# A two-layer token mixer on one core: four VectorE operations moved to ScalarE and GpSimd, the row loop written out, the issue timetables redrawn

### What does this kernel compute?

```
xn = layernorm(x)
x  = x + attention0(xn) * silu(experts(xn))        # 16 heads of 8; one of 8 experts for each token
xn = layernorm(x)
s  = window_and_latent_attention(xn)               # 16 local heads, 8 latent heads, gates
g  = two_layers(xn)                                # below, twice
out = x + s * silu(g)

layer(x):                                          # for each of two layers
    h = shift_token(x)
    q, k, v = split(h @ wqkv);  q, k normalised, scaled, rotated
    x = x + local_attention(q, k, v) @ wo          # 8 heads of 64, windows of 64
    h = layernorm(shift_token(x)) * lg + lb        # "feed-forward rows' scale"
    a, g = split(h @ w1 + b1)
    x = x + (a * gelu(g)) @ w2 + b2                # b2 is "the second product's offset"
```

### What was edited?

1. `xnT_f = fnT * lg + lb` becomes one ScalarE `Identity` activation with a scale and a bias per partition, in `feed_scalar` ahead of the Gelus; VectorE's L1736 goes.
2. The two `kT_b` writes become two ScalarE activations with a `picks` scale, behind the two of the queries; VectorE's L1316 goes.
3. `x_f + b2` is issued by GpSimd right behind its power in `feed_gpsimd`, with a semaphore `f_bias`; VectorE's L1748 goes, and its L1746 waits for `f_bias` and signals `f_x` itself.
4. The loop over rows 2 to 14 is a Python loop: thirteen copies of the iteration stand in the program with constant addresses.
5. All timetables have new numbers.

```diff
-A_TIMES = ((14, 15, 106, 113), (0.5, 2.7, 101.3, 102.4))
-B_TIMES = ((0, 1, 4, 5, 17, 25), (121.6, 126, 135.3, 142, 166, 185))
-H_TIMES = ((0, 30), (122.1, 194.3))
+A_TIMES = ((14, 15, 106, 113), (3.2, 3.7, 102.3, 103.4))
+B_TIMES = ((0, 1, 4, 5, 17, 25), (121.6, 126, 135.3, 142, 166, 182.7))
+H_TIMES = ((0, 30), (124.6, 193.9))
...
-        plan_b = [(1, "bxnT", ["act"]), (2, "q", ["act"]), (2.2, "k", ["dve"]), ...
+        plan_b = [(1, "bxnT", ["act"]), (2, "q", ["act"]), (2.2, "k", ["act"]), ...
...
-            half += [..., (feed_slot(l, 9), ("fnT", l), ["dve"])]
+            half += [..., (feed_slot(l, 9), ("fnT", l), ["act"])]
...
                 bring("q", qT_b[:, m, :], last=(m == 1), scale=picks[:, m:m + 1])
+            for m in range(2):
+                yield 2.2 + 0.1 * m
+                bring("k", kT_b[:, m, WIN:WIN + T], last=(m == 1), scale=picks[:, 2 + m:3 + m])
...
-            for m in range(2):
-                yield 2.2 + 0.1 * m
-                last = nc.vector.tensor_scalar(kT_b[:, m, WIN:WIN + T], bk.full(dve, "k")[:], picks[:, 2 + m:3 + m], None, ALU.mult)
-            last.then_inc(emptied, 1)
...
             nc.gpsimd.tensor_tensor(rs_f[:, 1, :], rs_f[:, 0, :], minus_half[:, 0:NT], ALU.pow).then_inc(f_rstd[l], 1)
+            nc.gpsimd.tensor_tensor(x_f[:], x_f[:], b2_s[:, l, :].unsqueeze(1).to_broadcast([P, NT, E]), ALU.add)\
+                .then_inc(f_bias[l], 1)
...
             shifted(("fx", l))
+            yield feed_slot(l, 10)
+            bring(("fnT", l), xnT_f[:], ACT.Identity, scale=lng_s[:, l:l + 1], bias=lnb_s[:, l:l + 1])
...
-            yield feed_slot(l, 10)
-            nc.vector.tensor_scalar(xnT_f[:], fk.full(dve, ("fnT", l))[:], lng_s[:, l:l + 1], lnb_s[:, l:l + 1],
-                                    ALU.mult, ALU.add).then_inc(emptied, 1)
...
             dve.wait_ge(f_w2[l], len(HC))
-            link(nc.vector.tensor_tensor(x_f[:].rearrange(flat), acc_b[:], x_f[:].rearrange(flat), ALU.add))
-            yield feed_slot(l, 20)
-            nc.vector.tensor_tensor(x_f[:], x_f[:], b2_s[:, l, :].unsqueeze(1).to_broadcast([P, NT, E]), ALU.add)\
-                .then_inc(f_x[l], 1)
+            dve.wait_ge(f_bias[l], 1)
+            nc.vector.tensor_tensor(x_f[:].rearrange(flat), acc_b[:], x_f[:].rearrange(flat), ALU.add).then_inc(f_x[l], 1)
...
-        with nc.Fori(2, B - 1) as b:
+        for b in range(2, B - 1):
             iteration(tiles(b), bass.ds(b + 1, 1), bass.ds(b - 1, 1), bass.ds(b - 2, 1))
```

More of the change, by code:

```diff
@@ L58 @@
 A_GROUP = (15, 37, 60, 84)
-A_TIMES = ((14, 15, 106, 113), (0.5, 2.7, 101.3, 102.4))
-B_TIMES = ((0, 1, 4, 5, 17, 25), (121.6, 126, 135.3, 142, 166, 185))
-H_TIMES = ((0, 30), (122.1, 194.3))
+A_TIMES = ((14, 15, 106, 113), (3.2, 3.7, 102.3, 103.4))
+B_TIMES = ((0, 1, 4, 5, 17, 25), (121.6, 126, 135.3, 142, 166, 182.7))
+H_TIMES = ((0, 30), (124.6, 193.9))
 FEED = ((0, 180), (0, 296))
 F_AT = {"sync": FEED, "gpsimd": FEED,
-        "tensor": ((1, 4.3, 4.6, 6.42, 8.55, 10.2, 11, 11.5, 11.8, 12.1, 13, 20.1, 21, 27.2, 29, 35.2, 37, 40, 42,
[7 rows of a table removed]
-        "scalar": ((1, 6.17, 8.55, 11.2, 12.3, 12.4, 20.4, 27, 27.2, 40, 42.6, 47, 60.8, 65.2, 68.5, 88.5, 90.2, 90.6,
[4 rows of a table removed]
-        "vector": ((4, 6.55, 7.1, 8.8, 12.5, 14, 22, 25.2, 26, 28.5, 29, 30, 34, 38.2, 39, 77, 79, 83, 87, 95, 101,
[4 rows of a table removed]
+        "tensor": ((1, 4.3, 4.6, 6.42, 8.65, 9.15, 9.55, 9.65, 11, 11.2, 11.8, 13, 19.5, 19.8, 20.1, 21, 27.2, 29,
[7 rows of a table added]
+        "scalar": ((1, 6.17, 8.3, 8.55, 9.05, 11.5, 12.5, 20.3, 20.4, 27, 27.2, 40, 42.6, 56.4, 60.8, 65.2, 68.5, 78,
[4 rows of a table added]
+        "vector": ((4, 6.55, 7.1, 9.3, 9.8, 10.72, 13.4, 13.6, 17, 18, 22, 26, 28, 29, 29.5, 30, 34, 38.2, 39, 48.7,
[6 rows of a table added]
 B_AT = 5
@@ L747, in mixer_kernel @@
         f_wo, f_mid = sem("f_wo"), sem("f_mid")
-        f_x, f_w2 = ([sem(f"{n}{l}") for l in range(DEPTH)] for n in ("f_x", "f_w2"))
+        f_x, f_w2, f_bias = ([sem(f"{n}{l}") for l in range(DEPTH)] for n in ("f_x", "f_w2", "f_bias"))
         f_tanh, f_out, f_stored = sem("f_tanh"), sem("f_out"), sem("f_stored")
@@ L767, in mixer_kernel @@
         plan_a += [(A_PROJ, "otokT", ["act"]), (A_PROJ + 2, "proj", ["dve"])]
-        plan_b = [(1, "bxnT", ["act"]), (2, "q", ["act"]), (2.2, "k", ["dve"]), (2.4, "gq", ["act"]), (2.6, "gkv", ["dve"]),
+        plan_b = [(1, "bxnT", ["act"]), (2, "q", ["act"]), (2.2, "k", ["act"]), (2.4, "gq", ["act"]), (2.6, "gkv", ["dve"]),
                   (3, ("bv", 0), ["act", "dve"]), (3.2, ("bv", 1), ["act", "dve"]), (3.4, "gates", ["act"])]
@@ L793, in mixer_kernel @@
                     plan_x += [(at + 2 + 0.3 * h, ("fav", l, n - 1, h), ["dve"]) for h in range(2)]
-            half += [(feed_slot(l, 1), ("fx", l), ["act"]), (feed_slot(l, 2.5), ("fback", l), ["dve"]), (feed_slot(l, 9), ("fnT", l), ["dve"])]
+            half += [(feed_slot(l, 1), ("fx", l), ["act"]), (feed_slot(l, 2.5), ("fback", l), ["dve"]), (feed_slot(l, 9), ("fnT", l), ["act"])]
             for c in range(len(HC)):
@@ L1168, in window_scores @@
                 if u == LH // 2:
-                    pe.wait_ge(*bk.brought("k", "dve"))
+                    pe.wait_ge(*bk.brought("k", "act"))
                 i, tp = divmod((u - LH // 2) // 2, 2)
@@ L1540, in feed_tensor @@
                 if c == 0:
-                    pe.wait_ge(*fk.brought(("fnT", l), "dve"))
+                    pe.wait_ge(*fk.brought(("fnT", l), "act"))
                 for product, col in (("fg", HID + c0), ("fa", c0)):
```

### Where does the old version spend its time?

One profiled execution on the slowest core, in us unless ns is written; L12 is line 12 of the kernel. 1 busy time (PEld: TensorE's weight loads), 2 busy tenths in 40 slices (PEclk: granted clock), 3 DMA queues, 4 the chain that ended last, 5 costly groups with the idle time before them and its releaser, 6 DMA issues. The chain is left out here.

```text
span 4495.2 us, 98331 instructions
## 1 busy us (share of the span) xinstructions
PE 3680.2 (82%) x41816; PEld 2066.2 (46%) x41816; DVE 2793.5 (62%) x5577; ACT 2120.2 (47%) x3710; POOL 734.5 (16%) x383
## 2 busy tenths in 40 slices
PE   5487788888888888888888887888888888888866
PEld 3067445453444545353444445453544444453543
DVE  7221567676666666676666666676676666676644
ACT  1252354545555454545555454545555454545533
POOL 2311012111111111111111111111111111111111
PEclk8589699898989899898999999998989898998978
DMA  5134101010100001010100001010101001010000
GB/s 161 60 106 151 32 19 26 21 27 24 26 19 19 19 23 25 21 27 24 26 19 24 14 24 25 21 27 23 26 21 29 19 11 27 19 27 23 4 10 3
DMA packets 130813, 140.56 MB, mean 31 GB/s; under 512 B 18004, under 2 KB 112702, under 8 KB 129854
## 3 DMA queue, kind: packets, MB, share of 16 engines
q1 hardware_dynamic: 120656, 105.16, 8.7%
q0 software_dynamic: 9712, 28.85, 2.1%
HBM read 81.27 MB, written 35.39 MB: 26 GB/s over the span
## 5 line engine op out<-in xcount | busy, mean ns | idle before, releaser
L1006 ACT ACTIVATE prob_a<-bank 128x512 f32<-128x512 f32 x1024 | 586.3, 599 | 613.7 <-PE bank L951 589.6
L1061 DVE TENSOR_REDUCE nmax_a<-bank 128x1 f32<-128x512 f32 x768 | 513.7, 688 | 467.7 <-PE bank L922 379.2
L1404 POOL TENSOR_TENSOR rn<-ss,minus_half 128x16 f32<-128x16 f32 x128 | 489.8, 3826 | 1273.4 <-DVE ss L1678 1273.4
L951 PE MATMUL bank<-Qst_a,Kst_a 74*128 74x512 bf16 x1024 | 416.7, 427 | 118.4 <-DVE nmax_a L1061 106.1
L1563 ACT ACTIVATE area<-bank 128x512 f32<-128x512 f32 x640 | 349.5, 601 | 292.5 <-PE bank L1455 225.1
L938 PE MATMUL bank<-prob_a,V_a 128*9 128x512 f32 x2048 | 322.4, 707 | 54.8 <-ACT prob_a L1006 52.1
L922 PE MATMUL bank<-Kst_a,Qst_a 72*128 72x512 bf16 x768 | 338.7, 441 | 31.3 <-ACT prob_a L1006 15.2
L1681 DVE TENSOR_TENSOR prob_f<-area,rotf 128x1024 f32<-128x1024 f32 x256 | 307.9, 1225 | 1.0
L1455 PE MATMUL bank<-wqkv_s,hT 128*128 128x512 f32 x384 | 218.7, 693 | 83.2 <-issue 72.1
L951 PEld LDWEIGHTS bank<-Qst_a,Kst_a 74*128 74x128 bf16 x1024 | 99.0, 100 | 347.5 <-DVE nmax_a L1061 235.0
L1667 DVE TENSOR_REDUCE nmax_f<-bank 128x4 f32<-128x512 f32 x256 | 166.9, 684 | 103.4 <-PE bank L1438 101.3
(11 more groups left out here) (291 smaller groups left out, 7214.0 us busy)
## 6 DMA issues: line engine op xcount, KB each, us to landing
Qst_a<-dq_a SPq DMA_DIRECT2D x192, 96.0 KB
Kst_a<-dk_a SPq DMA_DIRECT2D x192, 96.0 KB
dq_a<-prob_a SPq DMA_DIRECT2D x80, 128.0 KB, 2.4
dk_a<-prob_a SPq DMA_DIRECT2D x48, 128.0 KB, 2.4
area<-xs_d SPq DMA_DIRECT2D x39, 128.0 KB, 4.4
ys_d<-otok_f SPq DMA_DIRECT2D x39, 128.0 KB, 1.8
x_a<-in_x_in SPq DMA_DIRECT2D x16, 256.0 KB, 3.3
xs_d<-prob_f SPq DMA_DIRECT2D x4, 1024.0 KB, 9.2
```

Of the source, the lines that this page charges most:

```text
L951: nc.tensor.matmul(bk.take(pe, s)[:], Kst_a[:, g % RING, j, k * P:(k + 1) * P], Qst_a[:, g % RING, j, :], start=True, stop=True).then_inc( ...
L1006: nc.scalar.activation(dst, bk.full(act, product)[0:rows, :], func, **kw).then_inc(a_emptied["act"], 1)
L1061: nc.vector.tensor_reduce(out=nmax_a[:, g, t, j:j + 1], in_=bk.full(dve, f)[:], op=ALU.max, axis=AX.X, negate=True).then_inc(emptied, 1)
L1404: nc.gpsimd.tensor_tensor(rn[:, t % 2], ss[:, t % 2], minus_half[:], ALU.pow).then_inc(f_root, 1)
```

### What were the times without the change?

| | before |
|---|---|
| median of three runs | 4513.63 us |
| the profiled execution: its own time | 4496.99 us |
| the profiled execution: span from first to last instruction | 4495.2 us |
| mean granted TensorE clock | 0.883 |
| PE / DVE / ACT / POOL busy, share of the span | 82% / 62% / 47% / 16% |

### Did it help?

Change in run time: -3.4%.

| | before | after |
|---|---|---|
| median, run beside each other (8 runs each) | 4508.10 us | 4358.94 us (4346.65 to 4366.47) |
| ratio, 95% interval | 1 | 0.9661 [0.9643, 0.9679] |
| span of the profiled execution | 4495.2 us | 4352.8 us |
| mean granted TensorE clock | 0.883 | 0.909 |

What follows compares the result with a forecast made beforehand. No engine is near full, so the stage decides: TensorE beside A and last, VectorE in the 50 us after the hand-over. 43 + 18 + 20 + 3 = 84 us off 4497.0 gives 4413, with the runs' 16.6 offset 4430 us; range 4350 to 4505.

Steps and rivals of the forecast that it cites:

- The loop's edge: TensorE's branch back at the loop's end, 3.58 us on the path at twelve jumps: 43 us saved.
- the edge gives little: Rival: clock and waits behind the loop's edge take the 3.6 us back; 4466 us, chance 0.10.
- The hand-over: From A to B: b2 added beforehand makes layer 0's x_f ready earlier; 1.3 us in 15 iterations, 20 us saved.
- xnT_f on ScalarE: Between fnT and the first products: 0.81 us of VectorE becomes about 0.69 on ScalarE, before the Gelu table load; zero.
- The tables: Layer 0 later beside A may bare its chain, spread w2 products help the start; net 0, 30 us both ways.
- the tables pay too: Rival: the hand-over gives its full 3.3 us and the iteration's start 2 us; 4370 us, chance 0.14.
- The keys: Key writes leave VectorE where it is the bound after the hand-over: 1.2 us in 15 rows, 18 us saved.
- GpSimd's addition: b2's addition behind the power, between 0.69 and 14.6 us long, taken as hidden under 12.7 us of cover.
- only the moves cost: Rival: by the page, each GpSimd addition holds VectorE up for its own length, 34 us; 4464 us, chance 0.02.
- The last two iterations: Without A or B as cover, removed additions and the xnT_f exchange count in full, three feeds: some 3 us saved.
- the join at A's end: Slower rival: layer 0 issued later leaves its 7.7 us chain to fnT bare; 4546 us, chance 0.10.
- the marks that were to show it: First product after some 2.5 us, window to x_f near 143, x_f wait 1 to 2, VectorE 4.4 us less.

Runs made afterwards that it cites:

- e1: The kernel before with its loop over rows 2 to 14 written out and nothing else; ratio 0.9867 to the kernel before.
- e10: The changed kernel with layer 0's b2 alone back in a second VectorE addition at the feed's end; ratio 0.9776 to the kernel before.
- e4: The changed kernel with the old timetables throughout, moves and written-out loop kept; ratio 0.9868 to the kernel before.
- e11: The changed kernel with layer 1's b2 alone back in a second VectorE addition at the feed's end; ratio 0.9726 to the kernel before.
- e3: The kernel before with the new timetables alone, loop kept and nothing moved; ratio 1.0015 to the kernel before.
- e5: The kernel before with the new timetables and the loop written out, without the moves; ratio 0.9890 to the kernel before.
- e12: The changed kernel with the old tables up to A's end and the new ones from the hand-over on; ratio 0.9848 to the kernel before.
- e9: The changed kernel with b2's addition on VectorE instead of GpSimd, still beforehand, behind the normalisation; ratio 0.9674 to the kernel before.

### Why was the prediction right in direction and short in size?

**The loop's edge (43 us): right mechanism, too small.** 60 us alone, 77 by the ratio with all else changed (58 and 61 by the twelve iterations), so the rival "the edge gives little" is out. The term took the branch's 3.58 us. TensorE's idle time did go from 6.00 to 2.07 us, 3.9 us, near what was forecast; what came on top, about 1 us a jump, stays open. (The prediction's upper end, 6.2 us a jump, used a window of 147.8 us; the longest of the twelve was 148.7, which makes it 7.1.) The Trainium skill's Advanced Engine Details and Errata, section Control Flow Timing, with its 108 ns for a compare-and-branch, doesn't fit: e1 measured 5.0 us a jump, and the branch's own row is 3582 ns.

**The hand-over (20 us): this is the step that failed.** The prediction wrote "How much of the lead of 1.2 to 3.3 us arrives at the end of the iteration no row shows", set the ends at -2.5 and 3.3, and took 1.3. Those ends are about layer 0. Taking layer 0's addition alone back (e10) costs 52 us, 3.5 in each of 15 iterations, above the upper end; both layers' together 71. (Its lower end is 2.25 - 5.1 = -2.9 by its own numbers.) The lower end counted B's delay as 5.1 us for six passes "at the clock of that stretch". But the clock of that stretch, 0.83 in the earlier trace rows, went with the waits that the change took away: with the shorter wait the six products take 2.84 us, with the longer one 4.5. The prediction read that clock as a fact of the stage, and so priced a wait at its length alone. Nor did the lead arrive by the move alone: with the old tables (e4) the hand-over is 1.8 us shorter and the iteration isn't. It also costed layer 1's own addition of b2 at nothing, as "VectorE has slack" there; e11 puts 29 us on it by the ratio and 8.6 us by the twelve iterations, so its size stays uncertain, but it is a chain, not a load, that counts there.

**xnT_f on ScalarE (0 us): wrong, 32 us with the new tables.** With the old ones the start gained nothing from it (49.1 us in e1 and in e4), and A's end lost 1.36. The prediction compared the two durations (0.81 before, 0.78 now) and the table load. It left out the queues: at the start of an iteration VectorE executes A's maxima in order, and by the new tables xnT_f would have to stand behind one that waited; at A's end it stands on ScalarE with og_a, and the order of the two counts. The load of Gelu's table, which was feared, starts at 2349.38, beside the first products, as the forecast had it.

**The tables (net 0): right for the tables alone (1.0015), wrong in the sum.** The prediction priced each part as if the others weren't there. e3, e4 and e5 show that the tables and the moves are worth nothing apart and 93 us together. The rival "the tables pay too", 4370 us, was the nearest to the result, but by another way: it priced the hand-over and the start each by itself, and the new tables from the hand-over on gave nothing clear of the intervals without those beside A (e12). It was also this rival that took the range down to 4350, so that the range held owes something to luck.

**The keys (18 us): right as far as the runs can tell**, 14 us by the ratio, 17.8 by the twelve iterations, in B as forecast.

**GpSimd's addition (hidden): right.** Its line, shapes apart (busy us, mean ns, idle before):

```profile
L1413 POOL TENSOR_TENSOR x_f<-x_f,b_s 128x512 f32<-128x512 f32 x32 | 40.5, 1267 | 0.0
```

1.27 us, not 0.69 and not 14.6, with 11.3 us of cover. Against the copy of four columns that is (1267 - 183) / 508 = 2.1 ns a column, so that most of the copy's 183 ns was indeed not its columns, as far as two different operations can show it. The Trainium skill's GPSIMD Engine Reference, section Elementwise, came near: the estimate of 1.1 us from its cycles per element is 0.17 us short. The contention that the Trainium skill's GPSIMD Engine Reference, section Specifications, names for VectorE operations with two SBUF inputs had no occasion here: what runs beside GpSimd's addition reads PSUM, the normalisation and now and then one of A's maxima. The normalisation has a median of 402 ns for one of its four instructions in the changed kernel and 402 ns in e9, where GpSimd adds nothing. The rival "only the moves cost" falls with it.

**The last two iterations (3 us): hardly seen.** They have neither A nor B as cover; the first went from 185.7 to 185.6 us and the second from 26.7 to 26.1. The iteration before them, the last of the 15 that the prediction counted for its terms, gained nothing either (235.9 to 235.8 us); it has no next row's head beside B. Why it gained nothing stays open.

**The slower rival, the join at A's end**, did not come: from the residual's start to the finished x_f the changed kernel takes 2359.66 - 2339.95 = 19.7 us, the kernel before 21.7.

Of the marks that were to show it, the first product (2.09 us) and VectorE's busy time (168.34 to 164.27, 4.1 us less) came nearly as written; the window to layer 0's x_f came to 137.9 us instead of 143, and the wait for x_f to 0.89 instead of 1 to 2, both on the side of the larger gain.

### What carries over to other kernels?

Where TensorE's granted clock in a stage is below 1.00, part of the products' time there can be a price of the waits ahead of them, as in this hand-over: who took 0.72 us of waiting away got 1.70 us of the products' time back as well. So a forecast should state the products at both levels, from rows at either. Compare TensorE's busy time for the same number of products before and after; if it moved, as by 7.6 us an iteration here, look at the granted clock, as a count of idle time alone won't add up. And an instruction that is cheap and off the bound can still be the one to move, if it is the second step of a chain that TensorE waits for, or stands in order behind one that waits; moved work and the order it needs should be tried together, as each can look worthless alone.

### What did the runs show of the hardware that was not expected?

- 0.72 us more of waiting ahead of the layer-1 products (e10) went with a granted clock of 0.88 instead of 1.00 over the 14 us of the hand-over, in twelve windows of twelve, and six products of 128x512 took 4.54 us instead of 2.84. Over the eleven kernels with these products in this order, slow products followed a wait of 1.61 us for x_f in 48 iterations of 48, and one of 0.89 us in 12 of 84.
- A jump back to a loop's start cost 5.0 us an iteration in all (e1), 3.9 of it as TensorE's idle time ahead of its first product.
- A GpSimd addition of 128x512 float32 values, one operand broadcast, took 1.27 us, 1.8 times VectorE's 0.69, and did not lengthen VectorE's normalisation out of PSUM beside it (402 ns with and without).
